# Gates of 11 patterns carried by DMA, in-place silu and reordered layer ends in a two-layer attention and mixture-of-experts kernel

## What was changed

In the second layer the first three patterns stay with products of `sel`. The other eleven are carried: a second copy of the gates is put into columns 64 to 72 of `g2`, so that the transpose also gives them in rows 64 to 72; VectorE copies those rows to `gate_rows`, one DMA writes them to HBM, and further DMAs read each row back, repeated over the partitions that its expert owns, into one tile for each pattern. For carried units the silu is written back to its own PSUM bank, `hidden` multiplies it with the tile of gates, and the second multiplication takes the second up sum.

`gT` is filled in its lower 64 rows by ScalarE; GpSimd sets its upper 64 rows to zero, in the first layer after its parts of `wa_lo`, in the second after the last inverse root of the attention. Every spread product waits for that. One `keep_clock_up` product (its output isn't used) is added ahead of the wait for the second layer's gates, and one of three is taken from the start of the second attention. At the end of both layers the third product of the last two downs comes after both units' first two. The last unit of the second layer multiplies the second up sum with the gates first, and with the silu then. Two semaphores of ScalarE's inverse roots become one.

```diff
     def spreads_at(self, u):
-        return [p for p, v in enumerate(self.first_unit) if max(v, GATES_IN + 1) == u]
+        return [p for p, v in enumerate(self.first_unit) if max(v, GATES_IN + 1) == u and p < SPREAD[self.name]]
+    def carried(self, u):
+        return 0 <= u < self.units and self.pattern[u] is not None and self.pattern[u] >= SPREAD[self.name]
+SPREAD = {L0.name: len(L0.patterns), L1.name: 3}
+GATE_ROWS = 64
+GATE_GROUPS = [(p,) for p in range(3, 8)] + [(8, 9, 10), (11, 12, 13)]
@@ sync
+            sp.wait_ge(gate_rows_made, 1)
+            sp.dma_start(gates_in_hbm, gate_rows[GATE_ROWS:GATE_ROWS + L1.gates, :]).then_inc(gate_rows_made, 16)
+            sp.wait_ge(gate_rows_made, 17)
+            for n, group in enumerate(GATE_GROUPS):
+                sp.wait_ge(w1_loaded[n], 16)
+                for p in group:
+                    for r0, rows, e in segments(L1.patterns[p]):
+                        sp.dma_start(gate_tiles[r0:r0 + rows, p - SPREAD[L1.name], :],
+                                     gates_in_hbm[e:e + 1, :].to_broadcast([rows, TOK]))\
+                          .then_inc(gates_carried[n], 16)
@@ gpsimd
             for n in range(len(WA_PIECES)):
                 wa_lo_part(n)
+            pool.wait_ge(wa_lo_made, len(WA_PIECES))
+            pool.memset(gT[GATE_ROWS:P, :].bitcast(F32), 0.0).then_inc(wa_lo_made, 1)
+            pool.wait_ge(wa_lo_made, len(WA_PIECES) + 1)
...
+            pool.wait_ge(r_made, 7)
+            pool.memset(gT[GATE_ROWS:P, :].bitcast(F32), 0.0).then_inc(r_made, 1)
+            pool.wait_ge(r_made, 8)
@@ tensor
                     if u >= 4:
                         pe.wait_ge(S.silu, 2 if u == 4 else u - 1)
+                        if L.carried(u - 2):
+                            pe.wait_ge(S.h, u - 1)
...
                             pe.wait_ge(S.h, u - 3 if u < 7 else u - 2)
+                            if L.carried(u - 3):
+                                pe.wait_ge(S.gated, L.gated_through(u - 3))
...
                     if u == GATES_IN:
                         pe.wait_ge(S.silu, 1)
+                        if L is L1:
+                            keep_clock_up(1, to=G_BANKS[0])
                         pe.wait_ge(S.gates, 1)
...
                         pe.wait_ge(S.gT, 1)
+                        pe.wait_ge(*((wa_lo_made, len(WA_PIECES) + 1) if L is L0 else (r_made, 8)))
+                        if L is L1 and p == 0:
+                            pe.wait_ge(gate_rows_made, 1)
...
-                        down(v)
+                        down(v, (0, 1, 2) if v < L.units - 2 else (0, 1))
+                for v in (L.units - 2, L.units - 1):
+                    down(v, (2,))
...
                     if w == ("tq", 0, 0):
-                        keep_clock_up(3)
+                        keep_clock_up(2)
@@ scalar
-                    for part in halves_of(L, u):
-                        act.activation(act_t[0:w, u % 2, part], a_bank(u)[0:w, part], ACT.Silu).then_inc(S.silu, 1)
+                    for part in [slice(0, TOK)] if L.carried(u) else halves_of(L, u):
+                        to = a_bank(u)[0:w, part] if L.carried(u) else act_t[0:w, u % 2, part]
+                        act.activation(to, a_bank(u)[0:w, part], ACT.Silu).then_inc(S.silu, 1)
...
-                        act.copy(gT[:, :], bank[G_BANKS[0]][:, :]).then_inc(S.gT, 1)
+                        act.copy(gT[0:GATE_ROWS, :], bank[G_BANKS[0]][0:GATE_ROWS, :]).then_inc(S.gT, 1)
@@ vector
+                    if L is L1:
+                        dve.tensor_copy(g2[:, :, GATE_ROWS:GATE_ROWS + G].bitcast(F32), ghot[:, :, 0:G])
...
+                    if L.carried(u):
+                        a, b = a_bank(u)[0:w, :], gate_tile(u)[0:w, :]
...
+                    if L.carried(u):
+                        dve.wait_ge(S.h, u + 1)
+                        dve.tensor_tensor(h, h, b_bank(u)[0:w, :], ALU.mult).then_inc(S.gated, 1)
+                        return
@@ vector, last_unit
+                    if L.carried(u):
+                        tile_of_gates = gate_tile(u)
+                        dve.wait_ge(S.up, u + 1)
+                        dve.tensor_tensor(h32[0:w, u % H_BUFS, :], b_bank(u)[0:w, :], tile_of_gates[0:w, :], ALU.mult)\
+                           .then_inc(S.h, 1)
+                        dve.wait_ge(S.silu, u + 1)
+                        dve.wait_ge(S.h, u + 1)
...
                     for n, part in enumerate(halves_of(L, u)):
+                        if L.carried(u):
+                            dve.tensor_tensor(h[:, part], h[:, part], a_bank(u)[0:w, part], ALU.mult).then_inc(S.gated, 1)
+                            continue
...
                 for u in range(L.units):
+                    if L is L1 and u == GATES_IN:
+                        dve.wait_ge(S.gates_turned, 1)
+                        dve.tensor_copy(gate_rows[GATE_ROWS:GATE_ROWS + G, :],
+                                        bank[G_BANKS[0]][GATE_ROWS:GATE_ROWS + G, :]).then_inc(gate_rows_made, 1)
```

More of the change, by code:

```diff
@@ L114, with segments @@
 L1 = Layer("f1", E1 + 1, F1, E1, K1, 3)
-SEL_AT = {L0.name: 0, L1.name: len(L0.patterns) * P}
-SEL_COLS = (len(L0.patterns) + len(L1.patterns)) * P
+SPREAD = {L0.name: len(L0.patterns), L1.name: 3}
+SEL_AT = {L0.name: 0, L1.name: SPREAD[L0.name] * P}
+SEL_COLS = sum(SPREAD.values()) * P
 SEL_ROWS = P
+GATE_ROWS = 64
+GATE_GROUPS = [(p,) for p in range(3, 8)] + [(8, 9, 10), (11, 12, 13)]
+def segments(owners):
+    runs = []
+    for i, e in enumerate(owners):
+        if runs and runs[-1][2] == e:
+            runs[-1][1] += 1
+        else:
+            runs.append([i, 1, e])
+    return runs
 WA_COLS = 3 * INNER
@@ L151, in constants @@
     for L in (L0, L1):
-        for n, owners in enumerate(L.patterns):
+        for n, owners in enumerate(L.patterns[:SPREAD[L.name]]):
             for i, e in enumerate(owners):
@@ L258, in build @@
         cmp_gt, cmp_eq = (sb(n, [P, TILES, E1 * E1], scope=scope_b) for n in ("cmp_gt", "cmp_eq"))
-        gT = sb("gT", [P, TOK], F32R, scope=scope_b)
+        gT = sb("gT", [SEL_ROWS, TOK], F32R, scope=scope_b)
         acc = sb("acc", [P, TOK], scope=scope_b)
+        scope_g = ExitStack()
+        gate_rows = sb("gate_rows", [P, TOK], scope=scope_g)
+        gate_tiles = sb("gate_tiles", [P, len(L1.patterns) - SPREAD[L1.name], TOK], scope=scope_g)
+        scope_g.close()
         w0_raw, w0_lo, w0_hi = split_weights("w0", L0.cols, scope_b)
@@ L336, in build @@
         w1_loaded = [sem(f"w1_loaded_{i}") for i in range(len(W1_PIECES))]
+        gate_rows_made = sem("gate_rows_made")
+        gates_in_hbm = nc.dram_tensor("gates_in_hbm", (L1.gates, TOK), F32, kind="Internal").ap()
+        gates_carried = w1_loaded[:len(GATE_GROUPS)]
         w0_hi_made, wa_hi_made, w1_hi_made = sem("w0_hi_made"), sem("wa_hi_made"), sem("w1_hi_made")
@@ L340, in build @@
         r_given, r_made = sem("variances_given"), sem("inverse_roots_made")
-        c_logs, c_roots, c_floor = sem("c_logarithms"), sem("c_inverse_roots"), sem("c_square_sums_floored")
+        c_roots, c_floor = sem("c_logarithms_and_roots"), sem("c_square_sums_floored")
         a_k, a_mctx, a_mean, a_om, a_xq, a_t, a_xqT, a_qp, a_vp, a_barred, a_q, a_vbd, a_s, a_sm, a_exp, \
@@ L766, in up, with down @@
                     mm.then_inc(S.up, 1)
-                def down(u):
+                def down(u, parts=(0, 1, 2)):
                     w, at = L.width[u], L.at(u) + 2 * L.width[u]
                     last = u == L.units - 1
-                    pe.wait_ge(S.hi, u + 1 + last)
+                    if 0 in parts:
+                        pe.wait_ge(S.hi, u + 1 + last)
                     if u == 0:
                         pe.wait_ge(S.silu, 3)
-                    for q, (wt, ht) in enumerate(((w_hi, h_hi), (w_lo, h_hi), (w_hi, h_lo))):
+                    for q in parts:
+                        wt, ht = ((w_hi, h_hi), (w_lo, h_hi), (w_hi, h_lo))[q]
                         if q == 2:
@@ L778, in down @@
                                        start=(u == 0 and q == 0), stop=(u == L.units - 1 and q == 2))
-                    mm.then_inc(S.down, 1)
+                    if 2 in parts:
+                        mm.then_inc(S.down, 1)
                 if L is L1:
@@ L1122, in silu @@
                     act.wait_ge(S.up, u + 1)
-                    if u >= 2:
+                    if u >= 2 and not L.carried(u):
                         act.wait_ge(S.h, u - 1)
-                    for part in halves_of(L, u):
-                        act.activation(act_t[0:w, u % 2, part], a_bank(u)[0:w, part], ACT.Silu).then_inc(S.silu, 1)
+                    for part in [slice(0, TOK)] if L.carried(u) else halves_of(L, u):
+                        to = a_bank(u)[0:w, part] if L.carried(u) else act_t[0:w, u % 2, part]
+                        act.activation(to, a_bank(u)[0:w, part], ACT.Silu).then_inc(S.silu, 1)
                 def h_high(u):
@@ L1130, in h_high @@
```

(28 more changed lines are left out.)

## What the kernel has to compute

```python
x = x + tanh(g_xattn[0]) * xattn0(layernorm(x), ctx, mask)
x = x + tanh(g_ffn[0])   * ffn0(layernorm(x))      # 4 experts, top 2, hidden 512
x = x + tanh(g_xattn[1]) * xattn1(ctx, layernorm(x), mask)
x = x + tanh(g_ffn[1])   * ffn1(layernorm(x))      # 8 experts, top 4, hidden 341, and a shared one

def ffn1(x):
    weights = top-4 softmax of (x @ Wg.T + routing_bias)
    out = swiglu(x, Ws1, Ws2, Ws3)                  # shared expert
    for e in range(8):
        h = silu(x @ W1[e].T) * (x @ W2[e].T)       # 341 hidden values for each token
        out = out + (h @ W3[e].T) * weights[:, e]
    return out
```

## Baseline

| what | before |
|---|---|
| median of 3 runs | 207.62 us (207.47 to 207.8) |
| the profiled execution's own time | 207.21 us |
| its span, slowest core | 205.1 us (cores: 204.1 to 205.1) |
| PE busy | 179.6 us, 88% |
| DVE / ACT / POOL busy | 130.5 / 129.5 / 126.8 us |
| L765 (up), three products of 68 | 26.9 + 26.7 + 26.7 us busy |
| L777 (down), three products of 40 | 15.9 + 15.7 + 16.3 us busy |
| L531 POOL h_lo, 38 of them | 48.6 us busy, 1293 ns each |
| chain that ended last | PE 53%, ACT 17%, DVE 13%, POOL 7% |

### Its profile

How to read it: one execution, slowest core, us unless ns; L and a number is a source line. 1 busy time by engine, 2 the same in 40 slices (tenths; PEclk the granted TensorE clock), 3 DMA queues, 4 the chain that set the end, 5 groups by cost and what they waited for, 6 DMA issues and landing times.

```text
span 205.1 us, 3102 instructions; the slowest of 8 cores (204.1 to 205.1 us)
## 1 busy us (share of the span) xinstructions
PE 179.6 (88%) x961; PEld 130.2 (63%) x961; DVE 130.5 (64%) x347; ACT 129.5 (63%) x291; POOL 126.8 (62%) x144
## 2 busy tenths in 40 slices
PE   0488898789999799999979899989969999999983
PEld 0356777568888456745664475756837888888861
DVE  1539647686656875588891767446678566566562
ACT  3048728999885747789995797830466354554451
POOL 0459974969579745359989498713034956656550
PEclk9999999999999999999999999999999999999999
DMA  5799999810000000000000000000000000000001
GB/s 117 171 263 307 342 312 339 326 44 3 0 2 0 0 0 3 2 2 0 0 3 0 0 0 3 2 0 3 0 0 0 2 3 0 0 0 0 3 0 53
DMA packets 4994, 11.82 MB, mean 58 GB/s; under 512 B 497, under 2 KB 2290, under 8 KB 4850
## 3 DMA queue, kind: packets, MB, share of 16 engines
q1 hardware_dynamic: 4258, 10.07, 16.1%
q0 software_dynamic: 144, 1.18, 1.7%
q10 hardware_dynamic: 576, 0.38, 0.7%
HBM read 11.36 MB, written 0.26 MB: 57 GB/s over the span
## 4 chain that ended last, share of the span: by engine, by line
PE 53%; ACT 17%; DVE 13%; POOL 7%; issue 5%; DMA 2%; ACTq 0%; DVEq 0%; POOLq 0%
PE bank L765 16%; PE bank L777 10%; ACT sc L1239 6%; PE bank L636 4%; POOL h_lo L531 4%; PE bank L958 3%; PE bank L874 2%; DMA ctxr<-in_ctx 2%; PE bank L749 2%; PE bank L905 2%; PE bank L841 2%; PE bank L925 2%; DVE sc L1661 2%; ACT act_t L1126 1%; POOL rs L519 1%
## 5 line engine op out<-in xcount | busy, mean ns | idle before, releaser
L531 POOL TENSOR_TENSOR h_lo<-h,h_hi 128x512 fp32r<-128x512 f32 x38 | 48.6, 1293 | 32.0 <-ACT h_hi L1136 32.0
L508 POOL TENSOR_TENSOR w_lo<-w_raw,w_hi 128x384 fp32r<-128x384 f32 (+1 forms) x40 | 39.5, 1007 | 9.8 <-DVE g L1515 2.9
L1126 ACT ACTIVATE act_t<-bank 128x512 f32<-128x512 f32 (+2 forms) x42 | 23.9, 579 | 25.3 <-PE bank L765 25.2
L1529 DVE TENSOR_TENSOR h<-act_t,bank 128x512 f32<-128x512 f32 x36 | 24.7, 687 | 22.5 <-ACT act_t L1126 22.4
L539 POOL TENSOR_TENSOR sc<-sc,small 128x320 f32<-128x320 f32 x32 | 22.9, 738 | 11.2 <-DVE small L1672 11.2
L1136 ACT CAST h_hi<-h 128x512 fp32r<-128x512 f32 (+2 forms) x42 | 24.7, 595 | 4.2 <-DVE h L1526 2.0
L765 PE MATMUL bank<-xs_hi,w_hi 128*128 128x512 f32 (+1 forms) x68 | 26.9, 395 | 0.0
L765 PE MATMUL bank<-xs_hi,w_lo 128*128 128x512 f32 (+1 forms) x68 | 26.7, 393 | 0.0
L765 PE MATMUL bank<-xs_lo,w_hi 128*128 128x512 f32 (+1 forms) x68 | 26.7, 393 | 0.0
L1540 DVE TENSOR_TENSOR h<-h,bank 128x512 f32<-128x512 f32 x36 | 24.2, 685 | 2.9
L1239 ACT ACTIVATE sc<-sc,small,rqb 128x320 f32<-128x320 f32 x32 | 20.7, 650 | 4.6 <-DVE small L1665 4.6
(11 more groups left out here) (220 smaller groups left out, 343.0 us busy)
## 6 DMA issues: line engine op xcount, KB each, us to landing
w_raw<-in_w SPq DMA_DIRECT2D x7, 576.0 KB, 19.2
w_raw<-in_w SPq DMA_DIRECT2D x8, 384.0 KB, 9.2
sel<-in_sel POOLq DMA_DIRECT2D x1, 1152.0 KB, 11.7
wa_raw<-in_wa SPq DMA_DIRECT2D x2, 384.0 KB, 13.9
w_raw<-in_w SPq DMA_DIRECT2D x1, 573.0 KB, 23.1
x_res<-in_x SPq DMA_DIRECT2D x2, 128.0 KB, 6.0
wA<-in_wA SPq DMA_DIRECT2D x1, 256.0 KB, 4.2
wo<-in_wo SPq DMA_DIRECT2D x1, 256.0 KB, 11.5
```

What stands on the lines that cost most here:

```text
L508: return pool.tensor_tensor(lo[:, at:at + width], raw[:, at:at + width], hi[:, at:at + width].bitcast(F32), ALU.subtract)
L531: pool.tensor_tensor(h_lo[0:w, u % HS_BUFS, :], h32[0:w, u % H_BUFS, :], h_hi[0:w, u % HS_BUFS, :].bitcast(F32), ALU.subtract).then_inc(S. ...
L1126: act.activation(act_t[0:w, u % 2, part], a_bank(u)[0:w, part], ACT.Silu).then_inc(S.silu, 1)
L1529: ins_ = dve.tensor_tensor(h, a, b, ALU.mult)
```

## Measured

The edit cost 1.0% of the run time.

The changed kernel takes 209.87 us (median of 4 runs, 209.38 to 210.01), against 207.68 us before on the same chip: 1.010 times as long (95% interval 1.008 to 1.012), so slower by 2.2 us. The forecast was 206.4 us.

What follows compares the result with a forecast made beforehand. The prediction took TensorE, issuing products without a gap, to bound the second mixture from its eighth unit. Its terms, -2.3 - 1.0 - 0.4 + 0.4 + 2.1 = -1.2 us, gave 206.4 us, range 204.6 to 207.9.

Steps and rivals of the forecast that it cites:

- The new wait: First layer's gates: spreads wait for GpSimd's memset behind wa_lo, start at 41.3 us, 2.1 us later, handed on to the end.
- The half microsecond for the memset: First layer's gates: estimated length of GpSimd's memset after wa_lo ends at 40.74 us, putting the spreads at 41.3 us.
- The clock: First layer, TensorE idle over 3 us: granted clock may halve, adding 1.8 us, giving 208.2 us; slower had chance 0.15.
- the strongest way to the slower side: First layer: granted clock falls after TensorE idles from 38.1 to 41.3 us, adding 1.8 us; slower had chance 0.15.
- the half: First layer: the granted clock's assumed level if it falls behind TensorE's idle stretch, products taking 0.46 for 0.23 us.
- the eight products: First layer, behind the idle stretch: eight products at 0.46 in place of 0.23 us, adding 1.8 us.
- The first layer's end: End of first layer: the reordered last downs give nothing, as the end waits for VectorE's low part.
- The second mixture: Second layer's mixture, TensorE-bound from its eighth unit: ten spreads of 0.23 us leave the chain, 2.3 us off, no gate wait.
- The last unit: End of second mixture, last up to last down: 1.0 us off 4.2 us, limit becoming GpSimd's low part of the unit before.
- The idle product taken out of the second attention: Start of second attention: a third of 2.58 us, 0.86 us, partly filled by the copies behind it, so 0.4 us off.
- the second mixture's start: Start of second mixture: VectorE's copies of the gates add 0.4 us.

## Looking back

### Why the prediction was wrong

**The main cause.** The change makes TensorE wait in the first layer for a memset that GpSimd reaches only behind its other work. That wait, and the fall of TensorE's clock behind it, cost 3.3 to 3.7 us: with the first layer's gates copied whole and the memset gone from that layer the kernel took 206.45 in place of 209.87 us. Put alone into the kernel before, the wait cost 3.7 us (211.21 against 207.52 us). A further 1.4 us came from the reordered end of the first layer: with that undone as well the kernel took 205.03 us. Without these two the rest of the change gains 2.5 us, and the prediction had its sign right.

**The new wait (right in place and size).** The prediction read that the memset would come behind the low part of `wa`, and put the spreads at 41.3 us, 2.1 us late. They started at 41.61 us, 2.19 us late when 0.25 us by which that core's gates were later anyway is taken off. The half microsecond for the memset was a guess that no row of the kernel before stood behind; it took 0.52 us. TensorE had work enough behind the wait, and so handed all of it on: with the wait alone put into the kernel before, the one core that kept its clock started its spreads 2.78 us later and ended 2.9 us later.

**The clock (the step that failed).** The prediction saw that TensorE would be idle for over 3 us and named a fall of the granted clock, 1.8 us and 208.2 us in all, as the strongest way to the slower side, but gave that side 0.15 and left it out of the sum. It was the likely case. In the changed kernel's profiled run TensorE was idle for 3.15 us on every core, and in that gap or right behind it six of eight cores fell to a granted clock of 0.50, for a stretch that began between 40.6 and 43.1 us; with the wait alone put into the kernel before it was seven of eight. Products 0.23 us apart became 0.43 us apart. Two idle products put into the gap, with the wait kept, took the fall away on all eight cores and 1.0 to 1.2 us off (208.71 us); by the runs with the wait alone, 3.7 less the wait's 2.2, the fall costs 1.5 us. The prediction named no row for the half and for the eight products; the runs show a granted clock of 0.50 for 3.4 us on the slowest core, in which the two spreads and six up products took 3.49 us in place of 2.05, so 0.44 us each where the prediction had 0.46. Its 1.8 us were thus a little much, and its 208.2 us still 1.7 us too low, for the most part since it had no second fall. As the time is that of the slowest of eight cores, a fall that each core has with a good chance is one that nearly every run pays for. The length of the gap did not settle it: with the wait alone put into the kernel before, one core kept the clock behind a gap of 3.15 us and another lost it behind the same gap (spans 207.3 and 209.6 us). What settled it is not shown.

**The first layer's end (a step that failed too).** The prediction held that the reordered end gives nothing, as it waits for VectorE's low part. That low part is indeed ready at the same point in either order. But the reordering moved the products that stood between two short waits (0.29 and 0.73 us) ahead of both, and left one wait of 1.28 us, with 0.46 us more soon after. Behind it four of the eight cores of the changed kernel lost the clock, and on the slowest the four idle products that follow took 5.08 us in place of 3.60. With the order of before put back, on top of the freed gates, no core lost the clock there and the kernel took 205.03 in place of 206.45 us: an order that seemed free cost 1.4 us. Why TensorE keeps its clock over one pattern of waits and not over the other on some cores was not taken further.

**The second mixture (right, and a little more).** Expected were 2.3 us for ten spreads off TensorE's chain; the lag on the kernel before shrank by 2.48 us over that stretch, and a unit takes 2.04 us. The gates came from HBM some 7 us after their transfers were issued and were never waited for. The forecast had 0.4 us lost at its start by VectorE's copies of the gates. Between the transposes of the gates and the first up product behind the spreads 0.5 us were lost: VectorE's copy of the gate rows takes 0.69 us, and the second spread product waits for a multiplication that comes behind it. Another 0.24 us went between the first transpose of q and the gates' transposes; which part of the change took them is not shown.

**The last unit (mis-sized).** Expected was 1.0 us; from the last up to the last down it now takes 3.86 us in place of 4.18, so 0.3 us less. The prediction named GpSimd's low part of the unit before as the new limit, which is right, but forgot what stands behind it: VectorE waits for it before its own two low parts, 0.76 us more. GpSimd also starts it no sooner, 1.67 us behind the last up against 1.74, since ScalarE still does the last silu first. In this kernel a semaphore makes VectorE hold back. At the first layer's end, where GpSimd has further work, the corresponding two VectorE instructions run beside its subtraction for `w_lo` and take 2.29 us, against 0.76 us here with GpSimd idle; whether GpSimd's work was what slowed them was not tried alone.

**The idle product taken out of the second attention (about right).** Expected were 0.4 us. In the kernel with both faults of the first layer undone the way from the first transpose of `acc` to the first of q is 10.1 us, against 10.7 before, 0.6 us less.

Without the clock the forecast sum was -1.2 us. With the measured sizes (2.2 for the wait, -2.5 for the second mixture, -0.3 for the last unit, -0.6 for the idle product, 0.5 and 0.2 for the second mixture's start) it would have been -0.5. The two falls of the clock, 1.2 to 1.5 and 1.4 us, turned that into 2.2 us. The sizes of the steps other than the wait and the two falls are read from marks in the traces; none of these steps was run alone.

### What to carry to other kernels

When a change makes TensorE wait, price two things: the wait, and the products behind it at the lower clock. Take the second as the likely case once the idle stretch is longer than any that the kernel had since its first loads came in (here 3.15 us, behind which six and seven of eight cores lost the clock, against 1.8 us in the kernel before, behind which none did), since the slowest of eight cores sets the time. A shorter stretch is not safe for that: 1.28 us with 0.46 us soon after cost four of eight cores the clock. A small setup job on another engine, such as a memset, belongs ahead of that engine's long work and not behind it, or its product should come with a copy that is made anyway. Reordering products around a wait that stays is not free either (here 1.4 us): look at how the idle pieces join.

### What the runs showed of the hardware

- One program on eight cores lost the clock at different places: in the changed kernel's profiled run four cores only near 42 us, two only near 74 us, and two at both. Spans of cores that had lain within 1.0 us (204.1 to 205.1) spread over 3.6 us (204.6 to 208.2).
- A fall of the clock did not always show in the time. In the kernel before, six of eight cores had a granted clock of 0.50 for a stretch between 16 and 26 us, while the weights came in and the DMA share was 0.99 or more (16 to 26 us, all eight cores). The two cores without it had spans of 205.0 and 205.1 us, the six with it 204.1 to 204.9 us.
- ScalarE's silu from PSUM back into the same PSUM bank took 582 ns for 128x512 in the changed kernel (15 of them), against 596 ns into SBUF (23 of them).
